# Self and cross attention: scores of the next four heads ahead of the second turn of the queries

**Profile.** How to read it: one execution, slowest core, us unless ns; L and a number is a source line. 1 busy time by engine, 2 the same in 40 slices (tenths; PEclk the granted TensorE clock), 3 DMA queues, 4 the chain that set the end, 5 groups by cost and what they waited for, 6 DMA issues and landing times.

```text
span 1071.5 us, 16795 instructions
## 1 busy us (share of the span) xinstructions
PE 959.2 (90%) x6224; PEld 701.2 (65%) x6224; DVE 477.1 (45%) x1821; ACT 426.2 (40%) x1102; POOL 38.9 (4%) x62
## 2 busy tenths in 40 slices
PE   4998998979969989898978989988799799898998
PEld 3765885655548767667846658756655587676677
DVE  2198235653433214593123952447343331148920
ACT  2597212322330024793245953034223200448921
POOL 3001100000000001000000100000000000010000
PEclk9999999896789999999989999989867999999999
DMA  7310313000000020000322003400000000200022
GB/s 230 113 43 1 118 43 117 2 2 1 1 2 1 1 79 1 1 2 1 118 64 80 2 1 118 144 16 2 1 1 1 1 1 1 79 0 2 1 67 81
DMA packets 25396, 41.14 MB, mean 38 GB/s; under 512 B 2496, under 2 KB 18960, under 8 KB 25312
## 3 DMA queue, kind: packets, MB, share of 16 engines
q1 hardware_dynamic: 22656, 33.25, 9.1%
q10 hardware_dynamic: 1744, 3.28, 1.0%
q0 software_dynamic: 912, 3.51, 1.0%
HBM read 38.98 MB, written 1.05 MB: 37 GB/s over the span
## 4 chain that ended last, share of the span: by engine, by line
PE 65%; DVE 22%; issue 6%; ACT 4%; ACTq 1%; POOL 1%; DMA 1%; SPq 0%; POOLq 0%; DVEq 0%
PE bank L777 33%; PE bank L793 10%; DVE masked L1234 9%; PE bank L766 7%; DVE probs L1255 5%; PE bank L648 4%; PE bank L802 4%; PE bank L689 3%; PE bank L753 2%; DVE qT L1265 1%; DVE h L1272 1%; DVE rsum L1247 1%; ACT probsT L1064 1%; ACT probs L1046 1%; PE bank L716 1%
## 5 line engine op out<-in xcount | busy, mean ns | idle before, releaser
L1046 ACT ACTIVATE probs<-masked,negmax 128x256 f32<-128x256 f32 x256 | 127.2, 500 | 14.7 <-DVE negmax L1234 14.2
L1234 DVE CUSTOM_DVE_ANT_0 masked<-bank,media 128x256 f32<-128x256 f32 x256 | 97.2, 419 | 67.0 <-PE bank L648 64.5
L1064 ACT ACTIVATE probsT<-bank 128x512 f32<-128x512 f32 (+1 forms) x128 | 59.3, 550 | 123.5 <-PE bank L689 73.8
L716 PE MATMUL bank<-ident,probs 128*128 128x128 f32 x528 | 81.3, 285 | 27.7 <-ACT probsT L953 18.0
L716 PEld LDWEIGHTS bank<-ident,probs 128*128 128x128 f32 x528 | 56.0, 141 | 62.7 <-ACT probsT L953 31.3
L777 PE MATMUL bank<-hT,w_gu 128*128 128x256 f32 (+1 forms) x384 | 84.7, 380 | 3.5 <-DVE hT L1210 3.5
L1255 DVE TENSOR_SCALAR probs<-probs,rsum 128x256 f32<-128x256 f32 x256 | 82.1, 363 | 4.6
L953 ACT ACTIVATE probsT<-bank 128x512 f32<-128x512 f32 x132 | 75.9, 581 | 12.7 <-PE bank L716 12.7
L777 PEld LDWEIGHTS bank<-hT,w_gu 128*128 128x128 f32 (+1 forms) x384 | 67.9, 179 | 19.3 <-DVE hT L1210 4.0
L648 PE MATMUL bank<-kT,qT 64*128 64x256 f32 x512 | 71.5, 400 | 0.0
L753 PE MATMUL bank<-probsT,v 128*64 128x256 f32 x512 | 64.8, 397 | 3.6 <-ACT probsT L953 3.6
(11 more groups left out here) (154 smaller groups left out, 1419.7 us busy)
## 6 DMA issues: line engine op xcount, KB each, us to landing
w<-L_W SPq DMA_DIRECT2D x8, 1024.0 KB, 6.3
w_kv<-L_Wkv SPq DMA_DIRECT2D x8, 512.0 KB, 4.7
w_q<-L_Wq SPq DMA_DIRECT2D x4, 1024.0 KB, 7.5
w_o<-L_Wo SPq DMA_DIRECT2D x4, 1024.0 KB, 10.2
w_gu<-L_v_gate SPq DMA_DIRECT2D x2, 688.0 KB, 4.4
w_gu<-L_l_gate SPq DMA_DIRECT2D x2, 688.0 KB, 5.7
w_gu<-L_v_up SPq DMA_DIRECT2D x2, 688.0 KB, 6.9
w_gu<-L_l_up SPq DMA_DIRECT2D x2, 688.0 KB, 8.1
```

The lines of the kernel that those rows point to most:

```text
L716: last = tr(PT[:, at:at + P], probs[:, m % PROBS, t, k * P:(k + 1) * P], ident[:, :])
L1046: last = nc.scalar.activation(probs[:, m % PROBS, t, :], scores, ACT.Exp, bias=negmax[:, m % SMALL, t:t + 1], scale=sign, accum_out=sums[: ...
L1064: nc.scalar.activation(probsT[:, n % PTS, 0:cols], src[:, 0:cols], ACT.Exp, scale=sign).then_inc(free, 1)
L1234: last = nc.vector.tensor_tensor_reduce(out=masked[:, buf, t, 0:cols], in0=bank_of(step)[:, t * T:t * T + cols], in1=mask, scale=1.0, scal ...
```

**Old kernel.**

- time, median of 3 runs: 1078.39 us (1073.22 to 1078.67)
- the profiled execution's own time: 1073.67 us
- its span in the trace: 1071.5 us
- mean granted TensorE clock: 0.944 of full speed
- PE (TensorE matmul) busy: 959.2 us, 90%
- DVE (VectorE) busy: 477.1 us, 45%
- ACT (ScalarE) busy: 426.2 us, 40%
- chain that ended last: PE 65%, DVE 22%, issue 6%, ACT 4%

**Computes.**

```python
x = rms_norm(hidden_states, ln_in_w)
mixed = jnp.where(vm, x @ v_qkv, x @ l_qkv)
q, k, v = (heads(t, 16, 16) for t in jnp.split(mixed, 3, axis=-1))
q, k = apply_rotary(q, k, position_ids, l)
ctx = sdpa(q, k, v, causal=True)                 # softmax(q k^T / sqrt(16)) v
hidden_states = residual + jnp.where(vm, ctx @ v_dense, ctx @ l_dense)
ci = rms_norm(hidden_states, ln_post_cross_w)
cq = heads(ci @ cq_w, 16, 8)
ck, cv = jnp.split(encoder_outputs @ ckv_w, 2, axis=-1)
cctx = sdpa(cq, heads(ck, 16, 8), heads(cv, 16, 8), causal=False)
hidden_states = hidden_states + cctx @ cdense_w
...
```

**Patch.** In each turn of the pipeline, "scores" of group `g` is listed before "again" of group `g - 1`. Both lists, TensorE's and that of the other engines, come from the same calls; ScalarE has no work for "scores" of these stages and VectorE none for "again", so their own orders stay as they were. The order in which uses take the seven banks changes with TensorE's.

```diff
         for g in range(len(groups) + 2):
-            if 0 <= g - 1 < len(groups):
-                step("again", phase, *groups[g - 1])
             if g < len(groups):
                 s, j = groups[g]
                 run("scores", phase, s, 4 * j + 4, 4 * j)
+            if 0 <= g - 1 < len(groups):
+                step("again", phase, *groups[g - 1])
             if g >= 2:
                 step("values", phase, *groups[g - 2])
             if 0 <= g - 1 < len(groups):
```

**Outcome.** Faster: a run takes 1.4% less time than it did.

The changed kernel takes 1060.43 us (median of 4 runs, 1060.15 to 1060.51) against 1076.04 us for the kernel before (median of 4, 1073.22 to 1078.67): a ratio of 0.9855, 95% interval 0.9822 to 0.9888. The two profiled executions are 13.2 us apart in span, 1071.5 to 1058.3 us.

The account below looks back on a forecast made before the run. Bound: TensorE in cross attention; in self attention TensorE, with a VectorE chain every second group. Terms 3.2 + 2.8 + 3.2 = 9.2 us gave 1069 us, range 1061 to 1080.

Parts of the forecast that it names:

- the steady groups of the self attention: Self attention: VectorE's maxima begin about 0.4 us sooner, so each pair of groups gains about 0.4 us; eight pairs, 3.2 us.
- those of the cross attention: Cross attention: TensorE gets back only the weight load's 0.20 us wait for an exponential; fourteen groups, 2.8 us.
- the four stage starts: Stage starts: second scores run inside the first turn's wait for maxima, the turn's copy stands bare; 0.8 us net each, 3.2 us.
- the wait that was to go: Cross attention: the weight load's 0.20 us wait for an exponential, which TensorE was to get back.
- another pattern of waits: Granted clock, average 0.944: a changed pattern of waits may move it; no size was given.
- the earlier place: Self attention: the four heads' scores start where the turn of the queries stood, 0.32 us earlier.
- the first exponential in place of the second: Self attention: the scores' fourth bank waits for the previous group's first exponential, not the second, 0.41 us earlier.
- The feared price: Bank order: flipped scores wait until VectorE has drained two of the new heads, not one.
- The strongest way to a slower kernel: A new 0.7 us wait in each of 32 groups takes back the gain, adds 13 us: 1091 us; slower had chance 0.10.

**Why the prediction was right and where it fell short.**

The forecast was 1069 us, 9.2 us less than before, by three terms: 3.2 us in the steady groups of the self attention, 2.8 us in those of the cross attention, 3.2 us at the four stage starts. The kernel took 1060.43 us, 0.6 us under the low end of the range; the traces show 13.2 us. The direction and the place held, and the mechanism held in the self attention and at the stage starts; in the cross attention the wait that was to go stayed. The step that failed is that the sum had no term for the granted clock: the prediction said that another pattern of waits may move it, and put that at nothing. By the estimate below up to 6.3 of the 13.4 us came with the clock, and the waits and the order gave at least 7.1.

**The main cause.** With the scores ahead of the turn (the second transposition of the queries), and the banks dealt out in that order, the stretch from the self attention's first scores to the end of the cross attention went from 128.36 to 121.85 us in one iteration and from 128.70 to 121.82 us in the other, and no other stretch changed by more than 0.4 us. TensorE's idle time there fell by 1.9 us in each and its busy time by 4.6 and 5.0 us, at a mean granted clock of 0.82 instead of 0.80. By the traces' record of the clock its lower level (0.50 of full speed) took 51.2 us of this stretch in each iteration before and 44.4 us after; TensorE was busy in 48.83 and 49.64 us of that before and in 42.91 and 42.96 us after. A values product of 16 matmuls takes 0.86 us at the upper level and 1.5 us at the lower, less than twice as long. So by this estimate at most half of the difference, 3.0 of the 6.5 us in one iteration and 3.3 of the 6.9 us in the other, came with the clock.

**The stage starts: mis-sized, 3.2 us forecast, 5.7 us measured** with the new order there and nowhere else. The waits were priced nearly right: idle time fell by 1.7 and 2.4 us an iteration, 0.9 to 1.2 us a start where 0.8 was forecast, 4.1 us in all. The other 1.6 us are busy time, which the term did not count. About half of the 5.7 us shows in the stretch between the attentions, which ran at a granted clock of 1.00 and not 0.90. But the lower clock had not become rarer on the whole, it had moved: it took 51.2 us of the two attentions and what lies between in each iteration, as before, 3.4 us less between the attentions and 3.4 us more in the self attention. Between the attentions TensorE's busy time fell by 1.6 us an iteration, and in the self attentions it rose by 1.2 and 1.0 us.

**The steady groups: 6.0 us forecast, 7.1 us measured** with the new order everywhere but at the starts, which is close in part by luck. In the self attention the step was right: in the changed kernel a pair of groups takes 9.20 us instead of 9.58, 0.38 us where 0.4 was forecast, and the wait for VectorE in it falls from 0.71 to 0.33 us. In the cross attention a group takes 6.73 us instead of 6.88, 0.15 us where 0.2 was forecast, but not by the step that was named. That step was to give back the weight load's 0.20 us wait for an exponential; the wait did not go, it is 0.64 us in the changed kernel, for the first exponential. Where the 0.15 us come from was not separated. The count was too high, since the first and last groups of a stage belong to its start and end: three pairs and six groups a stage give some 4.1 us. What came on top can have come with the clock: with all but the starts in the new order the lower level took 47.8 and 44.2 us instead of 51.2, with TensorE busy in 46.33 and 44.18 us of it instead of 48.83 and 49.64, so by the same estimate at most 4.0 of the 7.1 us (the two estimates overlap). In the changed kernel the self attention's last values products ran at 0.86 us where the first of them took 1.51 us before, and that end of the stage is 1.4 us shorter in each iteration beside a wait that is 0.4 us shorter; in the kernel with all but the starts, 2.7 of its 7.1 us lay between the attentions. The two halves sum to 12.8 us of the whole 13.4, but stretch by stretch they don't add up, because the slow stretches move.

**What the clock hangs on was not found.** TensorE had stood idle 2.04 us when the clock fell at the self attention's end. Shortening just that wait to 1.66 us left the clock falling (1.50 us for the product) and the stretch of both attentions as long as before (257.49 against 257.06 us over both iterations); with the new order at the starts alone the wait was again 2.04 us and the clock stayed up (in one iteration it had fallen a pair of groups earlier). So it is not this wait by itself. The executions of the kernel before also differ among themselves: their mean granted clock was 0.944 up to 1074.5 us, 0.934 to 0.936 at 1077.4 to 1081.3 us and 0.925 or 0.926 from 1084.6 us on. The Trainium skill, "TensorE: Matmul & The Clock Gate", Part 1, says of a kernel's start that the number of slow matmuls varies between runs of the same kernel. These executions vary too, but no trace shows where; the two traces of the kernel before, both at 0.944, have the slow stretches at the same places. Each other kernel was traced once, so its share of the clock is that of one execution.

**Issue order and banks work only together.** The forecast named both, the earlier place and the first exponential in place of the second, and did not ask what either is worth alone. Neither saves time alone. With the new order and the old banks the kernel was slower, 1085.19 us: the four heads' scores start sooner, but the fourth head's bank still waits for the second exponential, VectorE's maxima begin no earlier (1.98 us after the causal product, as before), the turn is pushed behind that stall, and the cross attention ran at a granted clock of 0.62 and took 6.9 us more. With the old order and the new banks it was slower still, 1101.83 us: the turn now sits where it waits 0.72 us in the self and 1.25 us in the cross attention for the second exponential to free its bank. Put together, the scores need only the first exponential, and by the time they are through the turn's bank is free. The Trainium skill, "TensorE: Matmul & The Clock Gate", Part 3, The mechanism, has matmuls run strictly in order; the 0.72 us wait of a turn that held the scores back behind it agrees.

**The feared price did not come.** The strongest way to a slower kernel was a new wait of 0.7 us in each of 32 groups, as the flipped scores now need two of the new heads drained by VectorE. No flipped product in steady groups shows a wait for VectorE. A wait of that size does exist in this design, but at another place: it is the turn's, when only the banks change.

**What to carry to other kernels.**

When buffers are dealt from a ring in issue order, moving an instruction moves the buffers of all that follow: write down, for each use, whose drain it waits for in the old and the new order, before pricing the move. Price a moved wait by its own rows, but where the granted clock is below 1 in the stage leave the range open on both sides, for the clock can move with the pattern of waits in a way that no row of the kernel before shows: here less waiting came with a higher clock in the changed kernel (0.82 and not 0.80 over both attentions) and with a lower one (0.75) when the order changed without the banks. At the start of a pipeline, where nothing else fills a wait, issue the next group's independent work before the instruction that must wait.

**What the runs showed of the hardware.**

The granted clock in the cross attention of the kernel before averages 0.71 with TensorE busy for 57.77 of 64.32 us, and 0.75 in its steady groups, where TensorE's matmul side has no gap (6.88 of 6.88 us). So a low clock is not a sign of an idle engine here; which of the stage's traits lowers it was not tried. Nor did less idle time always bring a higher clock: with the new order and the old banks TensorE idled for 12.9 us of the first iteration's two attentions and not 17.3, at 0.75 and not 0.80. Small stalls went with large changes there: the cross attention's scores stalled longer by tenths of a microsecond a group, the clock in that stage was 0.62, and the stage took 6.9 us more; that the stalls lowered the clock is not shown. Executions of one kernel spread in steps with their mean granted clock, 1070.5 to 1074.5 us at 0.944 and 1084.6 to 1088.2 us at 0.925 or 0.926. And the time up to the first self attention, in code that is the same, was 177.7 and 178.4 us in two kernels and 180.9 to 181.8 us in the others, so single spans of kernels are compared best by the stretch that a change touches.
